# A graph layer whose selection masks are compared with a scalar per partition, and whose prologue is put in another order

### Which function is being tuned?

```python
h = relu(edge_feat @ W1 + b1)
w = (h @ W2 + b2).reshape(e, 4, MUL, MUL)          # w_000, w_011, w_101, w_110
s_e, v_e = s[src], v[src]                          # rows gathered by edge
m0 = ALPHA * (einsum('ei,eio->eo', s_e * sh0, w_000) + C110 * einsum('eim,em,eio->eo', v_e, sh1, w_110))
m1 = ALPHA * (einsum('ei,em,eio->eom', s_e, sh1, w_011) + einsum('eim,eio->eom', v_e * sh0, w_101))
out0 = segment_sum(m0, dst, n) + SI_SCALE * (s @ si_w0)
out1 = segment_sum(m1, dst, n) + SI_SCALE * einsum('nim,io->nom', v, si_w1)
x = layernorm(x + concatenate([out0, out1]))
```

### Which lines change?

The four masks of a pair are made by four `tensor_scalar` operations, each with one number per partition, in place of one `tensor_tensor` with a table of constants; ScalarE's masks read their numbers from the same small tile. `is_high` is compared with the 13 numbers one by one. The constants are loaded ahead of `dst`, `dst` is loaded in four parts, and the window's first nodes once per pair of batches. VectorE splits the bias before it works on `dst`, and the reduction that makes the flag stands behind the splitting of the table.

```diff
             load_src(0, 0)
-            load_src(1, 1)
-            sp.dma_start(dst_sb[:, :], dst).then_inc(dst_in, 16)
-            sp.dma_start(first_sb[:, :], dst_first.broadcast_to([P, padded * TILES])).then_inc(dst_in, 16)
-            sp.dma_start(lane_first[:, :], first_cols).then_inc(dst_in, 16)
             for to, what in ((cst[:, :], consts), (self_w[:, :], self_in_w), (w1_sb[:, :], w1),
                              (b1_sb[:, :], b1), (w2_sb[:, :], w2), (b2_sb[:, :], b2)):
                 sp.dma_start(to, what).then_inc(consts_in, 16)
+            sp.dma_start(first_sb[:, :, :].rearrange("p q t -> p (q t)"), dst_first.broadcast_to([P, n_groups])
+                         ).then_inc(first_in, 16)
+            sp.dma_start(lane_first[:, :], first_cols).then_inc(first_in, 16)
+            for k in range(CHECKS):
+                part = slice(k * 2 * n_groups // CHECKS, (k + 1) * 2 * n_groups // CHECKS)
+                sp.dma_start(dst_sb[:, part], dst[:, part]).then_inc(dst_in[k], 16)
             load_edges(0, 0)
+            load_src(1, 1)
             sp.dma_start(x_rest, x_table).then_inc(table_in, 16)
...
             pe.wait_ge(zeroed, 4)
+            hidden_pair(0, 0)
             pe.wait_ge(bias_split, 7)
-            hidden_pair(0, 0)
...
-            dve.wait_ge(dst_in, 48)
             dve.wait_ge(consts_in, 16 * 6)
-            some = padded * TILES // CHECKS
...
+            dve.wait_ge(first_in, 32)
+            dve.scalar_tensor_tensor(out=neg_place, in0=first_sb[:, :, 0], scalar=cst[:, C_LANE:C_LANE + 1],
+                                     in1=lane_first[:, :], op0=ALU.add, op1=ALU.subtract).then_inc(checked, 1)
+            pairs_each = padded // 2 // CHECKS
+            for k in range(CHECKS):
+                at, w = k * pairs_each, 2 * TILES * pairs_each
+                dve.wait_ge(dst_in[k], 16)
+                local, dst_of = (a[:, k * w:(k + 1) * w].rearrange("p (q b t) -> p b q t", b=2, t=TILES)
+                                 for a in (neg_local, dst_sb))
+                for b in range(2):
+                    dve.scalar_tensor_tensor(out=local[:, b], in0=first_sb[:, at:at + pairs_each, :], scalar=MID_NEAR,
+                                             in1=dst_of[:, b], op0=ALU.add, op1=ALU.subtract).then_inc(checked, 1)
...
-                dve.tensor_tensor(masks[s][:, 0:SOME_LOWS, :],
-                                  key_row[s][:, :].unsqueeze(1).broadcast_to([P, SOME_LOWS, P]),
-                                  key_const[:, :, :], ALU.is_equal).then_inc(keys_compared, 1)
+                for low in range(SOME_LOWS):
+                    op = dve.tensor_scalar(masks[s][:, low, :], key_row[s][:, :], lane_key[:, low:low + 1], None,
+                                           ALU.is_equal)
+                op.then_inc(keys_compared, 1)
...
-                for at in range(0, picks, some):
-                    dve.tensor_tensor(
-                        is_high[:, at:at + some, :],
-                        pick_high[:, at:at + some].unsqueeze(2).broadcast_to([P, some, highs]),
-                        high_const[:, :].unsqueeze(1).broadcast_to([P, some, highs]),
-                        ALU.is_equal).then_inc(highs_found, 1)
-                dve.wait_ge(highs_found, 1 + HIGH_PARTS)
+                for high in range(highs):
+                    dve.tensor_scalar(is_high[:, :, high], pick_high[:, :], high, None,
+                                      ALU.is_equal).then_inc(highs_found, 1)
+                dve.wait_ge(highs_found, 1 + highs)
...
             find_highs()
             split_table()
+
+            dve.wait_ge(viol_row, 1)
+            dve.tensor_reduce(worst[:, 0:1], win_ps[0:1, 0:P], AX_X, ALU.max).then_inc(checked, 1)
+            dve.wait_ge(checked, 3 * CHECKS + 4)
+            dve.tensor_scalar(general[:, :], worst[:, 0:1], MID_NEAR, None, ALU.is_gt).then_inc(flag_ready, 1)
```

More of the change, by code:

```diff
@@ L76 @@
 LOW_PARTS = 4
-HIGH_PARTS = 4
 PIECES = 3
@@ L95, in build @@
           sh, w1, b1,
-          w2, b2, self_in_w, consts, key_consts, high_consts, minus_keys, out, n_tiles):
+          w2, b2, self_in_w, consts, lane_keys, out, n_tiles):
     n_nodes = out.shape[0]
@@ L99, in build @@
     padded = 2 * first_cols.shape[1]
+    n_groups = padded // 2 * TILES
     n_iters = -(-n_batches // UNROLL)
@@ L109, in build @@
     assert X_VEC + S_COL == HALF
-    highs = high_consts.shape[1]
+    highs = x_table.shape[1] // (LOWS * ROW)
     picks = n_pairs - 1 - FREE
@@ L143, in build @@
         neg_local = dst_sb[:, :].bitcast(F32)
-        first_sb = sb("first_sb", [P, padded * TILES], I32)
+        first_sb = sb("first_sb", [P, padded // 2, TILES], I32)
         lane_first = sb("lane_first", [P, padded // 2], I32)
@@ L157, in build @@
         x_low = sb("x_low", [P, LOWS, highs, ROW], F32R)
-        key_const = sb("key_const", [P, SOME_LOWS, P], I16)
-        minus_key = sb("minus_key", [P, SOME_LOWS])
+        lane_key = sb("lane_key", [P, LOWS])
         key_distance = sb("key_distance", [P, SOME_LOWS, P], BF16)
-        high_const = sb("high_const", [P, highs], I32)
         pick_nodes = sb("pick_nodes", [P, picks], I32)
@@ L200, in build @@
         consts_in = sem("consts_in")
-        dst_in = sem("dst_in")
+        dst_in = [sem(f"dst_in{k}") for k in range(CHECKS)]
+        first_in = sem("first_in")
         src_in = [sem(f"src_in{s}") for s in range(2)]
@@ L320, in _ @@
             load_src(0, 0)
-            load_src(1, 1)
-            sp.dma_start(dst_sb[:, :], dst).then_inc(dst_in, 16)
-            sp.dma_start(first_sb[:, :], dst_first.broadcast_to([P, padded * TILES])).then_inc(dst_in, 16)
-            sp.dma_start(lane_first[:, :], first_cols).then_inc(dst_in, 16)
-            for to, what in ((cst[:, :], consts), (self_w[:, :], self_in_w),
-                             (w1_sb[:, :], w1),
+            for to, what in ((cst[:, :], consts), (self_w[:, :], self_in_w), (w1_sb[:, :], w1),
                              (b1_sb[:, :], b1), (w2_sb[:, :], w2), (b2_sb[:, :], b2)):
                 sp.dma_start(to, what).then_inc(consts_in, 16)
+            sp.dma_start(first_sb[:, :, :].rearrange("p q t -> p (q t)"), dst_first.broadcast_to([P, n_groups])
[4 more added lines that the diff above has]
+                sp.dma_start(dst_sb[:, part], dst[:, part]).then_inc(dst_in[k], 16)
             load_edges(0, 0)
+            load_src(1, 1)
             sp.dma_start(x_rest, x_table).then_inc(table_in, 16)
-            for to, what in ((key_const[:, :, :].rearrange("p a e -> p (a e)"), key_consts),
-                             (high_const[:, :], high_consts), (pick_nodes[:, :], pick_src), (minus_key[:, :], minus_keys)):
+            for to, what in ((lane_key[:, :], lane_keys), (pick_nodes[:, :], pick_src)):
                 sp.dma_start(to, what).then_inc(picks_in, 16)
@@ L619, in key_distances @@
                     op = act.activation(key_distance[:, low, :], key_row[s][:, :], ACT.Abs,
-                                        bias=minus_key[:, low:low + 1])
+                                        bias=lane_key[:, SOME_LOWS + low:SOME_LOWS + low + 1])
                 op.then_inc(key_distances_done, 1)
@@ L654, in _ @@
                            ACT.Copy).then_inc(table_split, 1)
-            act.wait_ge(picks_in, 16 * 5)
+            act.wait_ge(picks_in, 16 * 3)
             act.wait_ge(zeroed, 4)
@@ L742, in _ @@
                                      op0=ALU.mult, op1=ALU.add).then_inc(bias_split, 1)
[L744 to L747, removed]
+            dve.wait_ge(first_in, 32)
[10 more added lines that the diff above has]
+                                             in1=dst_of[:, b], op0=ALU.add, op1=ALU.subtract).then_inc(checked, 1)
+            dve.wait_ge(checked, 1)
+            dve.tensor_reduce(span[:, CHECKS:CHECKS + 1], neg_place, AX_X, ALU.max,
+                              apply_absolute_value=True).then_inc(checked, 1)
+            for k in range(CHECKS):
+                dve.wait_ge(checked, 2 * CHECKS + 2)
+                dve.tensor_reduce(span[:, k:k + 1], neg_local[:, k * w:(k + 1) * w], AX_X, ALU.max,
+                                  apply_absolute_value=True).then_inc(checked, 1)
+            dve.tensor_scalar(span[:, CHECKS:CHECKS + 1], span[:, CHECKS:CHECKS + 1], MID_NEAR - MID_FAR, None,
+                              ALU.add).then_inc(checked, 1)
+            dve.wait_ge(checked, 3 * CHECKS + 3)
+            dve.tensor_reduce(span[:, CHECKS + 1:CHECKS + 2], span[:, 0:CHECKS + 1], AX_X,
+                              ALU.max).then_inc(viol_ready, 1)
             dve.scalar_tensor_tensor(out=fold_w, in0=self_w[:, :], scalar=float(MUL) ** -0.5, in1=fold_w,
@@ L877, in find_highs @@
             def find_highs():
-                dve.wait_ge(picks_in, 16 * 5)
+                dve.wait_ge(picks_in, 16 * 3)
                 dve.tensor_scalar(pick_high[:, :], pick_nodes[:, :], KEYS.bit_length() - 1, None,
@@ L881, in find_highs @@
```

(18 more changed lines are left out.)

### Where does the old version spend its time?

The page is one execution under the profiler, slowest core; times in us unless marked ns, Lnnn a source line. Parts: engine busy times, 40 slices in busy tenths (PEclk is TensorE's granted clock), DMA queues, the critical chain, the costliest instruction groups (busy, mean ns, idle before and its releaser), DMA issues.

```text
span 3536.6 us, 95905 instructions
## 1 busy us (share of the span) xinstructions
PE 3193.4 (90%) x24279; PEld 1969.6 (56%) x24279; DVE 3141.1 (89%) x7095; ACT 2713.1 (77%) x9783; POOL 2663.6 (75%) x2741
## 2 busy tenths in 40 slices
PE   5999999999999999999999999999999999999997
PEld 3655555555555555555555555555555555555554
DVE  7999888888889888888888888888888888888887
ACT  5888777777777777777777777777777777777776
POOL 7777777777777777777777777777777777777774
PEclk9999999999999999999999999999999999999999
DMA  4111111111111111111111111111111111111111
GB/s 115 34 38 34 34 34 34 34 34 34 34 30 37 33 31 34 34 34 34 34 34 34 34 34 34 34 34 34 34 33 31 33 33 34 34 34 34 34 34 39
DMA packets 205847, 126.66 MB, mean 36 GB/s; under 512 B 107679, under 2 KB 180324, under 8 KB 205412
## 3 DMA queue, kind: packets, MB, share of 16 engines
q0 software_dynamic: 87584, 45.02, 9.3%
q1 hardware_dynamic: 118244, 81.43, 8.6%
HBM read 124.62 MB, written 1.60 MB: 36 GB/s over the span
## 4 chain that ended last, share of the span: by engine, by line
POOL 30%; PE 19%; issue 17%; DVE 15%; DMA 15%; DVEq 1%; POOLq 1%; ACT 1%; SPq 0%; ACTq 0%
POOL rows L412 30%; DMA rows<-x_rows_dram,src_slot 13%; PE pick_ps L475 7%; PE w_ps L445 4%; PE win_ps L458 4%; DVE prod L806 4%; DVE prod L796 4%; DVE win_sum L896 2%; DVE prod_s L784 2%; PE w_ps L439 2%; PE hid_ps L430 1%; DMA src_slot<-src_dram 1%; DVE sum_s L813 1%; DVE inputs L791 1%; ACT inputs L591 1%
## 5 line engine op out<-in xcount | busy, mean ns | idle before, releaser
L412 POOL DMA_INDIRECT rows<-x_rows_dram,src_slot x2737 | 2663.4, 973 | 840.5 <-issue 717.7
L591 ACT ACTIVATE inputs<-rows,sh_slot 128x32 f32<-128x32 f32 x3125 | 747.8, 310 | 754.4 <-DMA rows<-x_rows_dram,src_slot 690.4
L475 PE MATMUL pick_ps<-x_high,masks 128*128 128x384 f32 (+1 forms) x3104 | 1148.1, 370 | 0.0
L475 PE MATMUL pick_ps<-x_low,masks 128*128 128x384 f32 (+1 forms) x3104 | 1059.8, 341 | 0.0
L458 PE MATMUL win_ps<-prod,onehot 128*32 128x360 f32 x6250 | 638.2, 478 | 249.7 <-issue 172.2
L445 PE MATMUL w_ps<-w_sb,hidden 64*128 64x256 f32 x6250 | 818.5, 382 | 0.3 <-ACT hidden L579 0.3
L475 PEld LDWEIGHTS pick_ps<-x_high,masks 128*128 128x128 f32 x3104 | 585.8, 189 | 285.4 <-issue 282.7
L796 DVE TENSOR_TENSOR prod<-w_ps,inputs 128x768 f32<-128x768 f32 (+1 forms) x782 | 739.6, 946 | 0.0
L599 ACT ACTIVATE dist<-cst,dst_sb 128x32 f32<-128x32 f32 x3125 | 737.4, 308 | 0.4 <-issue 0.4
L445 PEld LDWEIGHTS w_ps<-w_sb,hidden 64*128 64x128 f32 x6250 | 611.3, 192 | 64.0 <-ACT hidden L579 0.8
L475 PEld LDWEIGHTS pick_ps<-x_low,masks 128*128 128x128 f32 x3104 | 587.7, 189 | 2.1
(11 more groups left out here) (71 smaller groups left out, 2232.5 us busy)
## 6 DMA issues: line engine op xcount, KB each, us to landing
feat_slot<-feat_dram SPq DMA_DIRECT2D x196, 256.0 KB
rows<-x_rows_dram,src_slot POOLq DMA_INDIRECT x2737, 2.4
node_slot<-pick_keys_dram SPq DMA_DIRECT2D x195, 64.0 KB
sh_slot<-sh_dram SPq DMA_DIRECT2D x196, 32.0 KB
src_slot<-src_dram SPq DMA_DIRECT2D x196, 8.0 KB
y_sb<-x_table_dram SPq DMA_DIRECT2D x1, 1664.0 KB, 11.2
dst_sb<-dst_dram SPq DMA_DIRECT2D x1, 1568.0 KB, 6.7
first_sb<-dst_first_dram SPq DMA_DIRECT2D x1, 1568.0 KB, 10.5
```

What stands on the lines that cost most here:

```text
L412: pool.indirect_dma_start(out=rows[:, u, t, :], out_offset=None, in_=x_rows, in_offset=bass.IndirectOffsetOnAxis(ap=src_slot[u // LOAD][:, ...
L475: mm = pe.matmul(pick_ps[:, 0:some * ROW], masks[s][:, low, :], table[:, low, 0:some, :].rearrange("p h c -> p (h c)"), start=low == 0 and ...
L591: op = act.activation(inputs[:, u % 2, t, 0:ROW], rows[:, u, t, :], ACT.Copy, scale=sh_slot[u // LOAD][:, u % LOAD, t, 0:1])
```

### What were the times without the change?

| | |
|---|---|
| time, median of 3 runs | 3542.13 us (3541.62 to 3543.99) |
| the profiled execution's own time | 3538.49 us |
| its span | 3536.6 us |
| TensorE busy | 3193.4 us (90%) |
| VectorE busy | 3141.1 us (89%) |
| ScalarE busy | 2713.1 us (77%) |
| GpSimd busy | 2663.6 us (75%) |
| chain that ended last | POOL 30%, PE 19%, issue 17%, DVE 15%, DMA 15% |
| granted TensorE clock | 0.99 |

### What did the forecast say?

The prediction took GpSimd's 2,737 indirect gathers to set the edge loop's pace, with slack on VectorE. From 3542 us it took 50 for the loop's gathers and 5 for the prologue: 3487 us, range 3460 to 3515.

### Faster or slower?

The edit saved 1.8% of the run time.

| | before | changed |
|---|---|---|
| time, median | 3541.88 us (4 runs, 3540.1 to 3543.99) | 3478.55 us (4 runs, 3476.54 to 3479.95) |
| ratio, 95% interval | | 0.9821 [0.9804, 0.9838] |
| span of the profiled execution | 3536.6 us | 3474.4 us |
| GpSimd busy | 2663.6 us | 2603.9 us |
| VectorE busy | 3141.1 us | 3235.0 us |

What follows compares the result with a forecast made beforehand.

Steps and rivals of the forecast that it cites:

- the prologue: Before the edge loop: constants first bring VectorE there some 8 us earlier, ending GpSimd's 3.96 us stall; 5 us in the sum.
- the loop's term: Edge loop: gathers no longer lengthened by the mask comparison give back 45 to 65 us; 50 us in the sum.
- The share of the comparison: Edge loop: the mask comparison accounts for some 65 us of about 80 us by which gathers are lengthened.
- How the gathers would pass: Edge loop: GpSimd expected to pass beside the four tensor_scalar or between them, bringing 45 to 65 us back.
- The prediction's reason: Mask comparison: four tensor_scalar with one SBUF tensor each replace a tensor_tensor with both inputs in SBUF; 45 to 65 us back.
- The slack: Edge loop: VectorE's 0.7 us of waiting per pair takes up the 0.1 to 0.2 us more that the masks may need.
- The feared way to slower: Masks: four tensor_scalar contend with GpSimd, 1.7 us for 0.69, VectorE's pair outgrows its slack; 3640 us; chance of slower 0.06.
- is_high stays near its cost: Prologue: making is_high was expected to cost VectorE about as much as before; no gain or loss entered for it.

### Why was the prediction right, and where it was wrong?

The prediction was 3487 us in a range of 3460 to 3515; measured were 3478.55 us, 63 us under before. The direction and the cause were right; the prologue was wrong, and the loop's term too small.

**Main cause.** GpSimd sets the pace of the edge loop with its 2,737 indirect gathers, and the mask comparison held them up. "Loop" here means everything from the 31st gather on, the first that needs a buffer to come free; the idle time between its gathers is 824.7 us in both kernels, so only their length can change it. In the kernel before, 187 loop gathers took more than 1.2 us where a free one takes 0.94, and all lengthening, the time above 0.944 us, came to 76.5 us; after the change no gather of the loop exceeds 1.14 us and the lengthening is 5.2 us. With the new masks alone in the old kernel the time fell by 61 us (3476.96 against 3538.12); with the old masks put back into the changed kernel it was 3541.25 us against 3538.12. The Trainium skill (SBUF — State Buffer, "Who interferes with whom") says that a VectorE instruction with two SBUF inputs contends with a GpSimd instruction that reads SBUF; the trace agrees, with a median of 1.26 us for a gather that starts under the old comparison.

**The share of the comparison** was forecast as some 65 us of about 80. In the kernel before, 71.5 us of the 76.5 sit in gathers that start while the comparison runs; with the comparison put back into the changed kernel it was 65.3 us of 70.9. Nearly right, and a little too small.

**How the gathers would pass** was left as "beside them or between them". The runs speak for between, though the traces show durations and not who holds what. With one tensor_scalar of 512 elements (0.49 us) the gathers that started under it were still lengthened by 20.6 us (3503.20 us, one execution). With four tensor_tensor of 128 elements, each with two SBUF tensors, it was 14.3 us (3489.82 us), at most 0.18 us for one gather, where one of the four takes 0.275 us. With four tensor_scalar it was 1.7 to 2.4 us in four traces. So cutting the instruction up alone takes away 51 us, and the operand's form alone, which also makes the instruction shorter, 45 us; together they take 63. The prediction's reason, one SBUF tensor in place of two, is only a part of it: the shorter instructions do as much. In the last case VectorE gives way: its four instructions take 0.87 us undisturbed and up to 1.09 us beside a gather.

**The loop's term of the sum was too small.** 50 us stood in it, from a range of 45 to 65; the loop gained 68.7 us. I kept a part of the lengthening for the new instructions, but only 2.2 us start under them.

**The slack** held. In the loop VectorE's mask instructions grew from 270 to 363 us, 0.24 us for each of 388 pairs, a little over the forecast of 0.1 to 0.2, and its wait for gathered rows fell from 268 to 123 us. The feared way to slower, in which the four instructions take 1 us more for each pair, needed four times that. Its 3640 us was also added up wrongly: 1.0 against 0.7 us of slack leaves 0.3 us a pair, where 0.25 was used, and some 3660 us.

**The prologue** is the step that failed: 5 us were to come back (the stall that it was read from is 3.96 us), since "is_high stays near its cost" and GpSimd's stall would go. VectorE did reach the loop 7.1 us earlier, and the stall of 3.96 us went. But `is_high` took 11.23 us in place of 5.62, and one gather lasted 11.66 us beside it, so that the 31st gather started 5.5 us later (53.83 against 48.35 us). Written into rows of its own, `is_high` took 4.16 us, no gather beside it took over 1.09 us, and the 31st started at 45.0 us. With the masks as before, the rest of the change measured 1.0007 [0.9998, 1.0017] of the time before: the prologue gave nothing that these runs resolve. Whether the late start costs anything at the end is not shown either: with `is_high` as before, the 31st gather started 8.5 us earlier than in the changed kernel, but the loop had 15.3 us of lengthening in place of 5.2, and the time was 3477.07 us. By the two traces, 19 us too little in the loop and 10 us too much in the prologue cancelled in part, and that the sum came as near as 8 us is luck to that extent.

### What carries over to other kernels?

Where GpSimd issues gathers at the kernel's pace, look for gathers that are longer than the median and for the VectorE instruction that stands beside them; the mean alone hid 76 us in 29 ns. Cutting such an instruction into short ones can be faster although VectorE then works longer, as long as VectorE has slack. A loop of instructions over the innermost index of a two-byte tile writes scattered elements: turn the tile instead, and look at what it does to the reader (here the product that reads it went from 592 to 943 ns, which over 388 products is 136 us more of VectorE's work; the one execution measured was not slower for it, 3472.06 us).

### What did the runs show of the hardware that was not expected?

A tensor_scalar of 388 two-byte outputs took 0.86 us when the outputs stood 26 bytes apart (11.23 us for 13) and 0.32 us when they were neighbours (4.16 us for 13), from the same int32 input. The 13 scattered ones, back to back, did not let a started gather finish for 10.7 us, and in the three other traces with this code one gather took 10.90 to 11.69 us. Four tensor_tensor of 1.4 us each, in the same place, let gathers pass with 1.07 to 1.16 us.

The tensor_scalar of the masks runs at about twice the rate of the tensor_tensor: 128x512 took 0.487 us and 128x128 at least 0.266, 0.58 ns for each further element, against 0.693 and 0.275 us, 1.09 ns. The Trainium skill (VectorE: DVE Perf Modes, "Mode 2×_2P — use both read ports for one tensor") describes a mode in which an instruction with one source reads its tensor through both ports, two results per cycle; the rates agree with that.
